# A decoder layer in fp32: own values weighed in 32-column tiles, and another order of keys, values, turns and copies

**Profiler page.** One profiled execution on the slowest core, in us unless ns is written; L12 is line 12 of the kernel. 1 busy time (PEld: TensorE's weight loads), 2 busy tenths in 40 slices (PEclk: granted clock), 3 DMA queues, 4 the chain that ended last, 5 costly groups with the idle time before them and its releaser, 6 DMA issues.

```text
span 169.3 us, 2841 instructions; the slowest of 8 cores (165.9 to 169.3 us)
## 1 busy us (share of the span) xinstructions
PE 161.2 (95%) x1114; PEld 142.3 (84%) x1114; DVE 119.3 (70%) x195; ACT 73.9 (44%) x168; POOL 3.0 (2%) x9
## 2 busy tenths in 40 slices
PE   7779987999999999999999999999999999999993
PEld 7655487989989769899999999888999999976883
DVE  1242808987978596989985988961955778785772
ACT  3101437837644501354339329464273181919110
POOL 0100000000000003000000000000000000000010
PEclk9999999999999999999999999999999999999999
DMA  3799999999969969998996966999967953000001
GB/s 85 168 298 325 319 343 327 340 331 353 352 240 298 317 236 317 294 360 275 260 285 255 288 273 244 259 271 332 345 197 238 343 219 163 2 0 0 4 0 62
DMA packets 8077, 40.73 MB, mean 241 GB/s; under 512 B 1280, under 2 KB 1792, under 8 KB 3840
## 3 DMA queue, kind: packets, MB, share of 16 engines
q1 hardware_dynamic: 8064, 40.55, 72.7%
HBM read 40.28 MB, written 0.26 MB: 239 GB/s over the span
## 4 chain that ended last, share of the span: by engine, by line
PE 61%; DMA 15%; DVE 11%; SPq 4%; ACT 4%; issue 3%; ACTq 0%; DVEq 0%
PE psum L717 22%; DMA raw<-in_key 8%; DMA raw<-in_out 7%; PE psum L697 5%; PE psum L699 5%; PE psum L698 5%; DVE split_lo L411 4%; PE psum L707 4%; PE psum L682 3%; PE psum L837 3%; SPq L226 3%; PE psum L794 3%; PE psum L875 3%; DVE probs L430 2%; ACT split_hi L286 1%
## 5 line engine op out<-in xcount | busy, mean ns | idle before, releaser
L411 DVE TENSOR_TENSOR split_lo<-raw,split_hi 128x1024 fp32r<-128x1024 f32 x28 | 33.9, 1219 | 5.1 <-ACT split_hi L286 5.1
L286 ACT ACTIVATE split_hi<-raw 128x1024 fp32r<-128x1024 f32 x28 | 29.0, 1048 | 5.5 <-DMA raw<-in_out 3.0
L717 PE MATMUL psum<-ctx,raw 128*128 128x128 f32 x256 | 30.9, 276 | 0.6 <-DMA raw<-in_key 0.6
L717 PEld LDWEIGHTS psum<-ctx,raw 128*128 128x128 f32 x256 | 29.7, 192 | 0.9 <-DMA raw<-in_key 0.8
L717 PE MATMUL psum<-xT,raw 128*128 128x128 f32 x256 | 29.9, 275 | 0.0
L717 PEld LDWEIGHTS psum<-xT,raw 128*128 128x128 f32 x256 | 29.4, 192 | 0.2
L313 ACT ACTIVATE xprobs<-xprobs,xnmax 128x128 f32<-128x128 f32 x32 | 12.5, 391 | 29.9 <-DVE xnmax L467 29.9
L295 ACT ACTIVATE probs<-probs,nmax 128x128 f32<-128x128 f32 x32 | 10.2, 390 | 12.0 <-DVE nmax L432 12.0
L697 PE MATMUL psum<-split_hi,head_hi 128*128 128x512 f32 x28 | 12.5, 446 | 0.0
L707 PE MATMUL psum<-raw,xT 128*128 128x512 f32 (+1 forms) x24 | 9.3, 529 | 2.0 <-DMA raw<-in_own_q 1.1
L699 PE MATMUL psum<-split_hi,head_lo 128*128 128x512 f32 x28 | 11.0, 394 | 0.0
(11 more groups left out here) (114 smaller groups left out, 244.0 us busy)
## 6 DMA issues: line engine op xcount, KB each, us to landing
raw<-in_key SPq DMA_DIRECT2D x8, 1024.0 KB, 15.3
raw<-in_query SPq DMA_DIRECT2D x8, 1024.0 KB, 7.1
raw<-in_out SPq DMA_DIRECT2D x8, 1024.0 KB, 7.7
raw<-in_value SPq DMA_DIRECT2D x7, 1024.0 KB, 11.0
pos<-in_pos SPq DMA_DIRECT2D x8, 256.0 KB, 13.5
raw<-in_own_q SPq DMA_DIRECT2D x2, 512.0 KB, 9.9
raw<-in_value SPq DMA_DIRECT2D x2, 512.0 KB, 11.5
raw<-in_own_out SPq DMA_DIRECT2D x1, 1024.0 KB, 18.3
```

The source lines that it names most:

```text
L286: nc.scalar.activation(half_of(split_hi, PLACE[m] % SPLIT, half), half_of(raw, m % RAW, half), ACT.Copy).then_inc(s_hi, 1)
L411: nc.vector.tensor_tensor(half_of(split_lo, PLACE[m] % SPLIT, half), half_of(raw, m % RAW, half), half_of(split_hi, PLACE[m] % SPLIT, half ...
L717: ins = nc.tensor.matmul(dst[:, h * P:(h + 1) * P], weights, rows[:, c, :], start=c == 0, stop=c == DC - 1)
```

**Starting point.**

| what | before |
|---|---|
| device time, median of 3 runs (lowest to highest) | 192.69 us (171.41 to 194.51) |
| profiled execution, its own time | 171.12 us |
| its span, slowest core (all cores) | 169.3 us (165.9 to 169.3) |
| TensorE matmul busy | 161.2 us (95%) |
| VectorE busy | 119.3 us (70%) |
| ScalarE busy | 73.9 us (44%) |
| DMA | 40.73 MB, mean 241 GB/s |

**Task.**

```python
# own attention, x is 128 x 512 per core, after a layer norm
xq, xk = _apply_rope(xq), _apply_rope(xk)          # 32 and 8 heads of 16
keys, values = jnp.repeat(xk, 4, axis=1), jnp.repeat(xv, 4, axis=1)
scores = jnp.einsum('bhsd,bhtd->bhst', xq, keys) * scale
probs = jax.nn.softmax(jnp.where(causal, scores, -jnp.inf), axis=-1)
out = jnp.einsum('bhst,bhtd->bhsd', probs, values)
x = x + out.transpose(0, 2, 1, 3).reshape(bs, seq, 512) @ w_o
...
# cross-attention, 32 heads of 128; keys and values come from the context
h_q, h_k, h_v = rmsnorm(x) @ w_q.T, ctx @ w_k.T, ctx @ w_v.T
score = softmax(where(mask, h_q @ h_k.T + position_bias, -inf))
x = x + (score @ h_v) @ w_out.T
```

**Modification.** Four things change together. The own weighing now has the values, padded with zeros to 32 columns, as weights and streams the turned probabilities: each product writes 32 partitions of one PSUM bank, two products (two heads of 16) add into one tile, and the result comes out turned, so that the turn of the rows goes. The sums come from the accumulator of the exponentials; their inverses are turned and spread over partitions by four products with a 0/1 matrix. The own steps run behind keys 0 to 3 and values 1 and 2, with the turn of probabilities two steps behind the scores and the weighing two heads at a time. The copies of projected keys move from VectorE to ScalarE.

```diff
-    order = [("own_kv", 0), ("own_q", 0), ("value", 0), ("key", 0), ("key", 1), ("value", 1), ("key", 2), ("value", 2)]
-    order += [("key", 3), ("own_out", 0), ("value", 3), ("key", 4), ("value", 4)]
+    order = [("own_kv", 0), ("own_q", 0), ("value", 0), ("key", 0), ("key", 1), ("key", 2), ("key", 3)]
+    order += [("value", 1), ("value", 2), ("value", 3), ("own_out", 0), ("key", 4), ("value", 4)]
...
-        probsT, wsum = share([("probsT", [P, 2, REP * P], F32)], [("wsum", [P, WSUM, D], F32)])
+        probsT, wsum = share([("probsT", [P, DC, REP * P], F32)], [("wsum", [P, WSUM, D], F32)])
...
+                nc.gpsimd.tensor_copy(spread.rearrange("h (n i) -> h n i", i=HD), identF[0:SH, 0:SH].unsqueeze(2).to_broadcast([SH, SH, HD])).then_inc(s_heads, 1)
...
-                        ins = nc.scalar.activation(probs[:, j % PROBS, r, :], probs[:, j % PROBS, r, :], ACT.Exp, bias=nmax[:, j, r:r + 1])
+                        ins = nc.scalar.activation(probs[:, j % PROBS, r, :], probs[:, j % PROBS, r, :], ACT.Exp, bias=nmax[:, j, r:r + 1], accum_out=osums[:, j, r:r + 1])
...
+                def kT_out(g):
+                    m = NUMBER[("key", g)]
+                    act.wait_ge(s_used, m + 1)
+                    nc.scalar.activation(kT[:, place_of(g), :], projection_bank(m), ACT.Copy).then_inc(s_kTout, 1)
...
+                act.wait_ge(s_spread, 1)
+                nc.scalar.activation(attn[:], inversePS, ACT.Copy).then_inc(s_inverse, 1)
...
-                    if j >= 2:
-                        dve.wait_ge(s_pv, j - 1)
-                    nc.vector.tensor_copy(probsT[:, j % 2, :], ownTurnPS[j % 2]).then_inc(s_pT, 1)
...
+                    if j >= DC:
+                        dve.wait_ge(s_pv, (j - DC) // 2 + 1)
+                    nc.vector.tensor_copy(probsT[:, j % DC, :], ownTurnPS[j % 2]).then_inc(s_pT, 1)
+
+                def own_attn_out():
+
+                    dve.wait_ge(s_pv, PAIRS)
+                    dve.wait_ge(s_inverse, 1)
+                    for half in range(2):
+                        nc.vector.tensor_tensor(xT[:].rearrange(flat)[:, COLS[half]], weighedPS[:, COLS[half]], attn[:, COLS[half]], ALU.mult).then_inc(s_attn, 1)
...
-                    half, first = j // (SKV // 2), j % (SKV // 2) * REP
-                    for r in range(REP):
-                        ins = nc.tensor.matmul(weighedPS[half][:, (first + r) * VW:(first + r + 1) * VW], probsT[:, j % 2, r * P:(r + 1) * P], vones[:, j, :], start=True, stop=True)
+                    for h in range(2):
+                        for t in range(DC):
+                            j, r = 2 * c + t // 2, t % 2 * 2 + h
+                            values = vpad[:, j, (1 - h) * HD:(3 - h) * HD]
+                            ins = nc.tensor.matmul(weighedPS[t * WIN:(t + 1) * WIN, c * P:(c + 1) * P], values, probsT[:, j % DC, r * P:(r + 1) * P], start=h == 0, stop=h == 1)
                     ins.then_inc(s_pv, 1)
+
+                def own_turn_sums():
+                    pe.wait_ge(s_rsum, 1)
+                    nc.tensor.transpose(sumsTurnPS[:, 0:P], rsum[:], identF).then_inc(s_sumturn, 1)
+
+                def own_spread_inverses():
+
+                    pe.wait_ge(s_sumT, 1)
+                    pe.wait_ge(s_heads, 1)
+                    for c in range(DC):
+                        ins = nc.tensor.matmul(inversePS[:, c * P:(c + 1) * P], spread[:, c * P:(c + 1) * P], rsumT[0:SH, :], start=True, stop=True)
+                    ins.then_inc(s_spread, 1)
...
                     if s < SKV:
                         own_scores(s)
+                    if s >= 5 and s % 2 == 1:
+                        own_weigh((s - 5) // 2)
                     if 0 <= s - 2 < SKV:
-                        own_weigh(s - 2)
-                    if 0 <= s - 1 < SKV:
-                        own_turn_probs(s - 1)
+                        own_turn_probs(s - 2)
...
-                for matrix in (("key", 0), ("key", 1), ("value", 1), ("key", 2), ("value", 2)):
+                for matrix in (("key", 0), ("key", 1), ("key", 2), ("key", 3), ("value", 1), ("value", 2)):
...
-                project(("key", 3), AB)
-                turn_rows(2, attn, s_attn, 2)
-                project(("key", 3), CD)
-                pe.wait_ge(s_rows, 2)
-                project_whole(NUMBER[("own_out", 0)], ownOutPS, xT).then_inc(s_used, 1)
+                own_turn_sums()
                 project(("value", 3), AB)
+                own_spread_inverses()
                 project(("value", 3), CD)
+                own_output()
```

More of the change, by code:

```diff
@@ L36 @@
 WROWS = PARTS * WIN
-VW = HD + 2
+VPAD = 3 * HD
+PAIRS = SKV // 2
 XH, DH = 32, 128
@@ L104, in decoder_layer @@
         var_eps, rstd = (sb(n, [P, 3], F32) for n in ("var_eps", "rstd"))
-        vones = sb("vones", [P, SKV, VW], F32)
         warm = sb("warm", [P, P], F32)
-        nmax, rsum = (sb(n, [P, SKV, REP], F32) for n in ("nmax", "rsum"))
+        nmax, osums = (sb(n, [P, SKV, REP], F32) for n in ("nmax", "osums"))
+        rsum, rsumT = (sb(n, [P, P], F32) for n in ("rsum", "rsumT"))
         mask = sb("mask", [P, P], U8)
@@ L112, in decoder_layer @@
         lastT_hi, lastT_lo = head_hi[:, 0], head_lo[:, 0]
+        spread = norm[0:SH, :]
         alphas = sb("alphas", [P, NK, DC], F32)
@@ L131, in decoder_layer @@
         qT, bases = share([("qT", [P, NWIN, P], F32R)], [("bases", [P, NK, DC, D], I8)])
-        probsT, wsum = share([("probsT", [P, 2, REP * P], F32)], [("wsum", [P, WSUM, D], F32)])
+        probsT, wsum = share([("probsT", [P, DC, REP * P], F32)], [("wsum", [P, WSUM, D], F32)])
         probs, xprobs, xprobsT = share([("probs", [P, PROBS, REP, P], F32)], [("xprobs", [P, 2, GH, P], F32), ("xprobsT", [P, BANK], F32)])
         kparts, xqT = share([("kparts", [P, SKV, PARTS, 2, HD], F32R)], [("xqT", [P, BANK], F32)])
-        kT, qparts = share([("kT", [P, NG, GH * DH], F32)], [("qparts", [P, NWIN, PARTS, WIN], F32R)])
+        kT, qparts, vpad = share([("kT", [P, NG, GH * DH], F32)], [("qparts", [P, NWIN, PARTS, WIN], F32R), ("vpad", [P, SKV, VPAD], F32)])
         val, kdiag = share([("val", [P, NG, GH * DH], F32)], [("kdiag", [P, SKV, 2, P], F32R)])
@@ L150, in decoder_layer @@
         ownKT_PS = [bank[n] for n in (7, 5)]
-        weighedPS = (bank[7], bank[6])
-        ownOutPS = bank[7]
+        weighedPS = bank[7]
+        sumsTurnPS = bank[2]
+        inversePS = bank[3]
+        ownOutPS = bank[6]
         probsTurnPS = bank[4]
@@ L169, in decoder_layer @@
         s_hi, s_lo, s_used = sem("hi_made"), sem("lo_made"), sem("matrix_used")
-        s_fill, s_madd, s_valid, s_ones, s_warm = (sem(n) for n in ("eps_filled", "mask_made", "valid_made", "ones_made", "warm_filled"))
+        s_fill, s_madd, s_valid, s_pad, s_warm = (sem(n) for n in ("eps_filled", "mask_made", "valid_made", "padding_made", "warm_filled"))
         s_chi, s_clo = sem("context_hi"), sem("context_lo")
@@ L179, in decoder_layer @@
         s_qturn, s_kturn, s_qT, s_kdiag, s_kdiag2 = (sem(n) for n in ("own_q_turned", "own_k_turned", "own_qT_out", "own_kdiag_out", "own_kdiag_second_out"))
-        s_score, s_masked, s_nmax, s_exp, s_pturn, s_pT, s_pv, s_rsum, s_attn = (
-            sem(n) for n in ("own_scores", "own_masked", "own_max", "own_exp", "own_probs_turned", "own_probsT_out", "own_weighed", "own_sums_inverted", "own_attn_out"))
+        s_score, s_masked, s_nmax, s_exp, s_pturn, s_pT, s_pv, s_attn = (
+            sem(n) for n in ("own_scores", "own_masked", "own_max", "own_exp", "own_probs_turned", "own_probsT_out", "own_weighed", "own_attn_out"))
+        s_heads, s_rsum, s_sumturn, s_sumT, s_spread, s_inverse = (
+            sem(n) for n in ("own_heads_spread", "own_sums_inverted", "own_sums_turned", "own_sumsT_out", "own_inverses_spread", "own_inverses_out"))
         s_kTout, s_valout, s_qTout = (sem(n) for n in ("kT_out", "values_out", "qT_out"))
@@ L244, in _ @@
                         sp.dma_start(const[:, P:2 * P], d["const"][:, P:2 * P]).then_inc(s_causal, 16)
+                    if matrix == ("key", 1):
+                        sp.dma_start(mask[:], d["mask"]).then_inc(s_mask, 16)
                     if matrix == ("value", 2):
-                        sp.dma_start(lnw[:], d["lnw"]).then_inc(s_lnw, 16)
-                        sp.dma_start(mask[:], d["mask"]).then_inc(s_mask, 16)
-                    if matrix == ("key", 3):
                         sp.wait_ge(s_kturn, 2)
@@ L252, in _ @@
                             load_pos(i)
+                        sp.dma_start(lnw[:], d["lnw"]).then_inc(s_lnw, 16)
                     if matrix == ("value", 4):
@@ L273, in _ @@
                 power(rstd[:, 0:1], var_eps[:, 0:1], s_ln[0], 3, s_rstd[0])
+                pool.wait_ge(s_ident, 16)
+                pool.wait_ge(s_rturn, 1)
+                nc.gpsimd.tensor_copy(spread.rearrange("h (n i) -> h n i", i=HD), identF[0:SH, 0:SH].unsqueeze(2).to_broadcast([SH, SH, HD])).then_inc(s_heads, 1)
```

(102 more changed lines are left out.)

**After the run.** Slower: a run takes 0.91% more time than it did.

The changed kernel took 173.69 us in the median of 17 runs (171.71 to 190.7), the kernel before 171.55 us (170.43 to 194.51, 17 runs). The ratio of the two is 1.0091 with a 95% interval of 1.0065 to 1.0118: 0.9% slower. The times of 183 us and more, in either kernel, are executions in which a die ran at a lower clock; the ratio leaves them out.

A forecast was written before the change was run, and what follows sets the result against it. TensorE was taken to bound the kernel from the first key projection on: 171.1 - 2.5 (weighing) - 1.3 (waits) + 0.5 (sums, less turned rows) + 0.6 (new waits) = 168.4 us, range 165.8 to 171.3 us.

The forecast's parts named there:

- 0.6 us of new waits around values 2 and 3 and the own output product: TensorE beside ScalarE's added accumulator reads (6 us), exponentials (10.2 us) and key copies: an allowance of plus 0.6 us.
- what TensorE saves there brings the end forward: From the first key projection at 22.6 us on, TensorE works in one row, so its savings shorten the kernel.
- The price of the weighing: Own weighing in four groups: nine slots for sixteen records, 1.0 us a group, 4.0 us against 6.5 us, saving 2.5 us.
- The two waits of 1.3 us: TensorE's waits for the exponentials (0.9 us) and the copy of turned probabilities (0.4 us): both should go, saving 1.3 us.
- The turn of the sums and the spread products: Added on TensorE: one transpose and four fp32 products that spread the inverse sums, 1.0 us.
- the turned rows that went: Four transposes on TensorE that the change removes, 0.5 us, set against the 1.0 us added: net plus 0.5 us.
- The other side: Tiles one after another (7.2 us), ScalarE delaying TensorE 3 us before own output product: about 175 us; over 2% slower 0.06.

**Why the prediction was wrong.**

The forecast was 168.4 us, 1.6% faster; measured was 0.9% slower, 173.69 us in the median.

**The main cause.** Counted from the start of key 0, TensorE came to query 0, and so to key 5 behind it, 5.4 us sooner, but ScalarE, which works in order, stood waiting to split value 5 until its load landed, with the copy behind it that frees key 5's bank. On core 3 TensorE stood still for 3.08 us, fell to half clock and lost a further 2.97 us in key 5 and the scores (1.80 + 0.81 + 0.35 us, each against the same records at full clock). With the copies of value 4 and query 0 put ahead of that split, and nothing else altered, the changed kernel took 167.14 us, a ratio of 0.981 to the kernel before, where it had 1.009. The same reordering in the kernel before gave 1.004, so this is what the change ran into and not a fault that cost both.

**The step that failed** is the one that allowed 0.6 us of new waits around values 2 and 3 and the own output product, and with it the sentence that what TensorE saves there brings the end forward. No wait arose where they were looked for, except on core 0: there TensorE waited 1.1 us for the layer norm behind the own output product, and this was swallowed by the next wait. The wait that counted, 2.4 to 3.4 us on every core, arose some 10 us further on, in code that the diff leaves alone. The timeline before showed what was needed: ScalarE's split of value 5 waited for its load until 71.03 us, the copy behind it ended at 72.6 us, and TensorE needed it at 74.17 us. That is 1.6 us of slack against a forecast saving of 2.7 us.

**The loads.** The load of value 5 did not come sooner by as much as TensorE did. On core 3 it was issued at 61.56 us before and at 57.39 us after, but landed at 71.03 and 69.23 us, that is 48.4 and 47.9 us behind the start of key 0: it took 9.5 us before and 11.8 us after, where the DMA engines stood at a share of 1.0 between 60 and 70 us (0.87 before). The rival cause, that the loads alone set the time from there on, is ruled out by the 167.14 us of the kernel with the copies put ahead: TensorE needs value 5 only after query 1, and there seven of its cores did not wait. On the eighth, its slowest, the load came later (70.07 us) and TensorE waited 0.8 us at that place, for the copy of key 5.

**The clock.** It was not in the forecast at all. With the wait filled by 14 idle products the kernel took 169.76 us, ratio 0.994: some 2.6 us of the loss is the half clock.

**The price of the weighing** was mis-sized, on the safe side. Forecast were nine slots of 0.11 us for a group of sixteen records, 1.0 us; measured 0.57 us each. All four tiles overlap, also the two records of one fp32 product with those of the next tiles: with the weighing doubled, sixteen more records took 0.43 us. The saving is 4.5 us (eight old groups of 0.81 to 0.92 us, 6.8 us, less four new ones, 2.3 us), not 2.5 us.

**The two waits of 1.3 us** went as forecast. The turn of the sums and the spread products cost 1.2 us (0.08 and 1.09 us from start to start) against the 1.0 us forecast, and the turned rows that went had taken 0.4 us, not 0.5 us. From key 0 to query 0 that makes 4.5 + 1.3 + 0.4 - 1.2 = 5.0 us, and 5.4 us were measured.

**The other side** was given as the tiles running one after another and ScalarE's accumulator reads holding up the own output product, 175 us. The direction came true and the reason did not: the 32 reads (0.19 us each) delayed no product there on any core. Of the moved key copies one did, later on: where ScalarE copies key 6 ahead of query 3, TensorE waits 1.0 us for query 3 on all cores, also in the kernel with the copies of value 4 and query 0 put ahead. About half of it is the key copy itself (0.47 us on core 3).

The account for core 3, from the start of key 0 to the end of the span: 146.7 us before, less 5.4 us, plus 3.1 us of waiting, 3.0 us of half clock and 1.0 us at the copies of key 6 and query 3, gives 148.4 us; measured were 148.4 us (169.8 - 21.38).

**What to carry to other kernels.**

When a stage gets faster, follow each in-order engine for some 10 us past it and note, for every place where it waits for a load, what stands behind it that TensorE needs and how much slack that has; the saving beyond the slack is lost. Put copies that free a bank ahead of work that waits for a load. A wait that TensorE did not have before is to be priced with the clock behind it, here up to as much again as the wait itself (on core 3, 3.0 us behind 3.1 us).

**What the runs showed of the hardware.**

Four 32-column tiles took 0.027 us for each further fp32 record that streams 128 columns, against 0.11 us undivided, although an fp32 product is two records in a row on the same tile, and 0.15 us for each group besides. With this fixed part, a group of sixteen records took 0.57 us, where sixteen undivided ones at 0.11 us would take 1.8 us, about three times as long. The Trainium skill, "TensorE: Matmul & The Clock Gate", section "Measured speedup vs the span model", has 2.38 times for three column tiles of M=32, N=512; the four tiles here came to 4.1 times for each further record (0.11 / 0.027). "TensorEngine Tiling (Array Packing)", section "Key Properties", of the same skill says that changing the tiling mode drains TensorE, which goes with the fixed 0.15 us, though no run here parts it from the start of the records.

The length of a standstill did not by itself decide on the clock. The cores of the changed kernel, with the mean granted clock of their span:

```profile
core 1: 167.8 us, clock 0.990
...
core 4: 166.2 us, clock 1.000
...
core 6: 167.8 us, clock 1.000
```

Core 1 stood still 2.44 us ahead of key 5 and its first half then took 3.51 us (70.03 to 73.54), at half clock; cores 4 and 6 stood still 3.08 and 3.16 us and kept the full clock (1.89 us). So did core 2 in this stage, after 2.83 us. What sets them apart the traces do not show. Since the metric is the slowest core, cores whose clock fell carry the result: 0, 3, 5 and 7, four of the five, have the four longest spans.
